# Row scores of the first sequence inside the projections, normalisation on ScalarE, one engine for the combination, four tokens to a partition

### Which function is being tuned?

```python
x = x + attn(layernorm(x))          # q, k, v = y @ W.T + b; softmax(q k / sqrt(8)) v, then @ Wo.T + bo
x = x + ffn(layernorm(x))
# ffn(y): shared = gelu(y @ Wfc_s + bfc_s) @ Wproj_s + bproj_s
#         p, i = top_k(softmax(y @ Wr), 2); p = p / sum(p)
#         routed = sum over the two experts e of p_e * (gelu(y @ Wfc[e] + bfc[e]) @ Wproj[e] + bproj[e])
#         return shared + routed
```

### What does the change do?

Seven of eight first normalisations move from VectorE to ScalarE (with a shift from GpSimd); v's bias is added later by GpSimd; q and k are split straight from PSUM. Row scores and maxima of the first sequence's first two groups are issued between the projections of sequences 4 to 7. Eleven matmuls on zeros run before the first weights are awaited. A partition holds four neighbouring tokens, so each partition's part of x, results and output is one run in memory. GpSimd's bias additions move into the first sequence's attention, sixteen fills of padding rows become one, and VectorE combines all eight sequences.

```diff
-        XNT_ACT = (1, 2, 3)
+        ROWS_FROM, ROWS_EACH, MX_AT = 4, ((0, 1, 1), (1, 1, 2), (1, 1, 2), (1, 1, 2)), 10
+        N_SCR, N_ZERO, N_WARM = 3, 3, 11
-        ORDER = [... "r0 s4 r1 r4 s5 r5 r6 s6 r7 s7".split()]
+        ORDER = [... "r0 r1 s4 r2 r3 s5 r4 r5 r6 s6 r7 s7".split()]
 ...
         def _(sp):
-            by_tile = x.rearrange("(n p) c -> p n c", p=P)
+            by_seq = x.rearrange("(b p n) c -> p b (n c)", p=P, n=NT)
 ...
-            for n in range(E):
-                sp.dma_start(to[:, :, 0:C], zero_sb[:, :, :]).then_inc(s_fill, 16)
-                    sp.dma_start(to[:, :, C:ROW].bitcast(u32), dump_sb[:, E + n, :, :]).then_inc(s_fill, 16)
+            def fill_slots():
+                sp.wait_ge(s_fillrows, 2)
+                sp.dma_start(to, y2s[1].rearrange("p n k c -> p (n k) c")).then_inc(s_fill, 16)
 ...
         def _(pool):
-            pool.wait_ge(s_gate, 3)
-            pool.wait_ge(s_mix, EARLY)
-            for n, b in enumerate(BY_POOL):
-                nc.gpsimd.tensor_tensor(r, r, gates, ALU.mult).then_inc(s_partp, 1)
-                nc.gpsimd.tensor_tensor(r[:, :, 0, :], r[:, :, 0, :], r[:, :, 1, :], ALU.add).then_inc(s_partp, 1)
-                nc.gpsimd.tensor_tensor(x_sb[:, some, :], x_sb[:, some, :], r[:, :, 0, :], ALU.add).then_inc(s_finp, 1)
 ...
         def _(act):
+            copy_xnT(0)
+            normalise(1)
+            for b in range(B):
+                first_part(b, 0)
+                if b + 1 < B:
+                    copy_xnT(b + 1)
+                first_part(b, 1)
+                if b + 2 < B:
+                    normalise(b + 2)
+                if b >= ROWS_FROM:
+                    store_v(b)
+                if b == B - 1:
+                    max_out(0, 0)
+                second_part(b, 0)
+                second_part(b, 1)
 ...
         def _(dve):
+            for b in range(B):
+                if len(first_rows(b, 1)):
+                    first_max(b, 0)
+                take_rest(b, 0)
+                first_max(b, 1)
+                take_rest(b, 1)
+                if b < ROWS_FROM:
+                    store_v(b)
+                if b in (0, 2):
+                    ln1_stats(3 + b // 2)
+                    ln1_moments(3 + b // 2)
+                first_max(b, 2 if len(first_rows(b, 1)) else 0)
+            for n in range(sum(sum(each) for each in ROWS_EACH), 2 * PAIRS):
+                row_max(n // PAIRS, n % PAIRS, n // PAIRS)
 ...
         def _(pe):
+            for n in range(N_WARM):
+                nc.tensor.matmul(ps[:, BK_M, :], mx_parts[:, :], q_op[0][:, 0, :], start=True, stop=True)
             pe.wait_ge(s_w1st, 16 * N_W1ST)
 ...
+            def first_scores(pair):
+                if pair == 0:
+                    pe.wait_ge(s_rest, 2 * ROWS_FROM)
+                for a in (2 * pair, 2 * pair + 1):
+                    row_scores(0, a // (J * NT), a % (J * NT))
+                if pair == MX_AT:
+                    pe.wait_ge(s_idbf, 1)
+                    pe.wait_ge(s_v, B - 1)
+                    max_rows(0, 0)
+            transpose_x(0)
+            for b in range(B):
+                project(b, 0)
+                if b + 1 < B:
+                    transpose_x(b + 1)
+                if len(first_rows(b, 1)):
+                    for n in first_rows(b, 0):
+                        first_scores(n)
+                project(b, 1)
+                for n in first_rows(b, 1):
+                    first_scores(n)
+                project_v(b)
+                for n in first_rows(b, 2 if len(first_rows(b, 1)) else 0):
+                    first_scores(n)
+            for n in range(sum(sum(each) for each in ROWS_EACH), J * NT):
+                first_scores(n)
```

More of the change, by code:

```diff
@@ L232, in block_kernel @@
         TILE_PARTS = (slice(0, 2 * NT), slice(2 * NT, B * NT))
-        N_WFFN = 2 * NE + 2
-        N_SCR = 3
+        N_WFFN = 2 * NE + 1
+        N_SCR, N_ZERO, N_WARM = 3, 3, 11
         N_ROUTE = 9
         N_LD = 6
-        XNT_ACT = (1, 2, 3)
+        ROWS_FROM, ROWS_EACH, MX_AT = 4, ((0, 1, 1), (1, 1, 2), (1, 1, 2), (1, 1, 2)), 10
+        BK_X = 0
+        LN1_SEQS = ((0,), (1,), (2, 3), (4, 5), (6, 7))
+        LN1_TILES = [slice(NT * some[0], NT * (some[-1] + 1)) for some in LN1_SEQS]
+        LN1_OF = [n for n, some in enumerate(LN1_SEQS) for _ in some]
         UP0, DN0 = 0, 4
@@ L251, in block_kernel, with q_bank, k_bank, v_bank @@
         SCORE_BANKS, LATE_BANKS = (7, 0, 1), (7, 0, 1, 2, 3)
+        def q_bank(b):
+            return 2 + b % 2 if b < ROWS_FROM else 1
+        def k_bank(b):
+            return 4 + b % 2 if b < ROWS_FROM else 6
+        def v_bank(b):
+            return BK_M if b < B - 1 else BK_X
+        def first_rows(b, place):
+            if b < ROWS_FROM or place >= len(ROWS_EACH[b - ROWS_FROM]):
+                return range(0)
+            n = sum(sum(each) for each in ROWS_EACH[:b - ROWS_FROM]) + sum(ROWS_EACH[b - ROWS_FROM][:place])
+            return range(n, n + ROWS_EACH[b - ROWS_FROM][place])
         def yt_step(b):
@@ L298, in block_kernel @@
         LAST_RSTD = 4
-        BY_DVE = tuple(b for b in range(B) if b not in BY_POOL)
-        ORDER = [("shared" if c == "s" else "routed", int(b)) for c, b in "r0 s4 r1 r4 s5 r5 r6 s6 r7 s7".split()]
+        ORDER = [("shared" if c == "s" else "routed", int(b)) for c, b in "r0 r1 s4 r2 r3 s5 r4 r5 r6 s6 r7 s7".split()]
         block = ctx.enter_context(nc.Block())
@@ L308, in _ @@
         def _(sp):
-            by_tile = x.rearrange("(n p) c -> p n c", p=P)
-            first, others = TILE_PARTS
-            sp.dma_start(x_sb[:, first, :], by_tile[:, first, :]).then_inc(s_x[0], 16)
+            by_seq = x.rearrange("(b p n) c -> p b (n c)", p=P, n=NT)
+            x_rows = x_sb.rearrange("p (b n) c -> p b (n c)", n=NT)
+            for n, some in enumerate((slice(0, 1), slice(1, 2))):
+                sp.dma_start(x_rows[:, some, :], by_seq[:, some, :]).then_inc(s_x[n], 16)
             for dst, src in ((id_sb, ident), (wq_sb, WqT), (wk_sb, WkT)):
@@ L359, in _ @@
                 store_parts(b, b % DEEP)
[L360 to L362 removed]
+                if b == 0:
                     load_group(0, 0)
[L364 to L373, removed]
[L374 to L378 removed]
+                elif b < 3:
+                    load_group(0, b)
+                elif b == B - 2:
+                    load_shift(0, 0)
+            def fill_slots():
+                sp.wait_ge(s_fillrows, 2)
+                to = slots[E * REGION:E * REGION + E * TR, :].rearrange("(e p) c -> p e c", p=P)
+                sp.dma_start(to, y2s[1].rearrange("p n k c -> p (n k) c")).then_inc(s_fill, 16)
             def load_experts(hg):
                 if hg == 0:
[L384 removed]
+                    sp.dma_start(b2_sb[:, :, :], b2.partition_broadcast(P)).then_inc(s_b2, 16)
                     sp.dma_start(b1_sb[:, :, :], b1).then_inc(s_wffn, 16)
@@ L456, in _, with max_split @@
         def _(pool):
-            def zero_scores(hg):
-                for op in (q_op, k_op):
-                    nc.gpsimd.memset(op[hg][:, :, :].bitcast(f32), 0.0).then_inc(s_const, 1)
             def ln1_rstd(n):
-                some = slice(2 * NT * n, 2 * NT * (n + 1))
+                some = LN1_TILES[n]
                 pool.wait_ge(s_ve, n + 1)
                 nc.gpsimd.tensor_tensor(rstd[:, some], var_eps[:, some], neg_half[:, some], ALU.pow).then_inc(s_rstd, 1)
+                if n > 0:
+                    pool.wait_ge(s_rstd, n + 1)
+                    nc.gpsimd.tensor_tensor(neg_shift1[:, some], neg_mean1[:, some], rstd[:, some], ALU.mult).then_inc(s_nshift, 1)
+            def max_split(g):
+                m = mx[:, g % 2, :]
+                pool.wait_ge(s_max, (g + 1) * (J * NT // 2))
+                wait(pool, s_mxTp, g)
+                nc.gpsimd.tensor_copy(mx_parts[:, 0:J * NT], m).then_inc(s_ms, 1)
+                pool.wait_ge(s_ms, g + 1)
+                nc.gpsimd.tensor_tensor(mx_parts[:, J * NT:2 * J * NT], m, mx_parts[:, 0:J * NT], ALU.subtract).then_inc(s_msp, 1)
             def third_parts(b):
@@ L607, in _, with add_bias, prepare_tables @@
             gather_v(0, 1)
[L608 to L616, removed]
-                nc.gpsimd.tensor_tensor(sl, sl, bo_sb[:, :].unsqueeze(1).to_broadcast([P, NT, C]), ALU.add).then_inc(s_xbo, 1)
-            pool.wait_ge(s_route, 16 * N_ROUTE)
-            nc.gpsimd.tensor_copy(fill_sb[:, :, :, C:ROW].bitcast(u32), dump_sb[:, 0:E, :, :]).then_inc(s_fillrows, 1)
+            def add_bias(b):
+                if b == 0:
+                    pool.wait_ge(s_xnv, 1)
+                    pool.wait_ge(s_xn, B - 1)
+                sl = x_sb[:, b * NT:(b + 1) * NT, :]
+                nc.gpsimd.tensor_tensor(sl, sl, bo_sb[:, :].unsqueeze(1).to_broadcast([P, NT, C]), ALU.add).then_inc(s_xbo, 1)
+            def prepare_tables():
+                nc.gpsimd.memset(fill_sb[:, :, :, 0:C], 0.0).then_inc(s_pad, 1)
```

(153 more changed lines are left out.)

168 lines of the change are left out of this document (67 added, 101 removed).

### What did one profiled run look like?

One profiled execution on the slowest core, in us unless ns is written; L12 is line 12 of the kernel. 1 busy time (PEld: TensorE's weight loads), 2 busy tenths in 40 slices (PEclk: granted clock), 3 DMA queues, 4 the chain that ended last, 5 costly groups with the idle time before them and its releaser, 6 DMA issues.

```text
span 644.7 us, 21587 instructions
## 1 busy us (share of the span) xinstructions
PE 600.4 (93%) x8072; PEld 410.9 (64%) x8072; DVE 522.2 (81%) x1092; ACT 449.2 (70%) x945; POOL 286.9 (45%) x478
## 2 busy tenths in 40 slices
PE   0877798999999999999999999999989999999996
PEld 0432154666555566575565565545789999999965
DVE  5999897999999999998998998933747777777568
ACT  0774186988988888888898888887335656565541
POOL 6774700013443452551451542535645555555640
PEclk9997598999999999999999999999999999999998
DMA  6179475622222231221312212100322222222184
GB/s 164 20 258 281 111 202 130 178 52 70 54 69 72 58 85 47 77 73 40 100 49 57 87 48 75 34 3 26 71 50 75 68 73 69 69 65 71 45 280 116
DMA packets 55052, 57.62 MB, mean 89 GB/s; under 512 B 15434, under 2 KB 45002, under 8 KB 54970
## 3 DMA queue, kind: packets, MB, share of 16 engines
q1 hardware_dynamic: 50650, 47.59, 27.6%
q0 software_dynamic: 4320, 8.89, 4.2%
HBM read 35.76 MB, written 20.42 MB: 87 GB/s over the span
## 4 chain that ended last, share of the span: by engine, by line
PE 77%; DVE 13%; DMA 3%; issue 2%; POOL 2%; ACT 1%; SPq 0%; DVEq 0%; POOLq 0%; ACTq 0%
PE ps L1333 17%; PE ps L1305 16%; PE ps L1348 16%; PE ps L1521 10%; PE ps L1509 10%; DVE mx L944 3%; DVE xn L894 3%; DVE x_sb L1247 3%; POOL slots L597 2%; DMA q_op<-mxT 2%; PE ps L1461 1%; PE ps L1367 1%; PE ps L1499 1%; PE ps L1470 1%; PE ps L1384 1%
## 5 line engine op out<-in xcount | busy, mean ns | idle before, releaser
L944 DVE TENSOR_REDUCE mx<-ps 128x2 f32<-128x1024 f32 x256 | 307.3, 1213 | 31.0 <-PE ps L1305 24.7
L786 ACT ACTIVATE probs<-ps 128x512 f32<-128x512 f32 x512 | 298.1, 599 | 42.3 <-PE ps L1333 22.8
L1333 PE MATMUL ps<-q_op,k_op 128*32 128x512 bf16 x2048 | 206.2, 384 | 6.9 <-DVE tab_e L1048 3.0
L1305 PE MATMUL ps<-k_op,q_op 96*32 96x512 bf16 x2048 | 168.5, 397 | 4.3 <-DVE mx L944 3.2
L1348 PE MATMUL ps<-probs,v_op 128*32 128x256 f32 x2048 | 160.5, 380 | 0.0
L840 ACT ACTIVATE probs<-ps,b_cur 128x128 f32<-128x128 f32 x284 | 80.9, 368 | 61.4 <-PE ps L1509 61.4
L1305 PEld LDWEIGHTS ps<-k_op,q_op 96*32 96x32 bf16 x2048 | 63.0, 98 | 62.2 <-DVE mx L944 22.4
L674 POOL DMA_INDIRECT results<-rest,row_id x71 | 71.7, 1009 | 68.5 <-DVE rest L1187 50.0
L1333 PEld LDWEIGHTS ps<-q_op,k_op 128*32 128x32 bf16 x2048 | 64.3, 96 | 53.1 <-DVE tab_e L1048 3.9
L1348 PEld LDWEIGHTS ps<-probs,v_op 128*32 128x32 f32 x2048 | 70.8, 110 | 40.1 <-issue 0.7
L597 POOL DMA_INDIRECT slots<-route_sb,slot_u x64 | 64.3, 1005 | 49.0 <-ACT probs L786 41.2
(11 more groups left out here) (160 smaller groups left out, 574.5 us busy)
## 6 DMA issues: line engine op xcount, KB each, us to landing
q_op<-q_scr SPq DMA_DIRECT2D x96, 96.0 KB
k_op<-k_scr SPq DMA_DIRECT2D x96, 96.0 KB
w_sb<-in_W SPq DMA_DIRECT2D x18, 256.0 KB, 4.3
probs<-slots SPq DMA_DIRECT2D x71, 64.5 KB, 1.8
q_scr<-probs SPq DMA_DIRECT2D x8, 384.0 KB, 2.6
k_scr<-probs SPq DMA_DIRECT2D x8, 384.0 KB, 3.3
k_scr<-probs SPq DMA_DIRECT2D x8, 256.0 KB, 3.8
probs<-results SPq DMA_DIRECT2D x4, 512.0 KB, 5.3
```

The source lines that it names most:

```text
L786: nc.scalar.activation(probs[:, i, j, :], ps[:, BANK["key", b, hg, s], :], ACT.Exp, scale=float(D) ** -0.5).then_inc(s_exp, 1)
L944: nc.vector.reduce_max(mx[:, slot % 2, 2 * p:2 * p + 2], ps[:, bank:bank + 2, :], AX.X).then_inc(s_max, 1)
L1305: last = nc.tensor.matmul(ps[c, BK_A + a % 4, :], q_op[hg][0:SH, j, P * i + c.start:P * i + c.stop], k_op[hg][0:SH, j, :], start=True, sto ...
L1333: last = nc.tensor.matmul(ps[c, bank, :], k_op[hg][:, j, P * i + c.start:P * i + c.stop], q_op[hg][:, j, :], start=True, stop=True)
```

### How long did it take before?

| what | value |
|---|---|
| time, median of three runs | 644.42 us |
| profiled execution: own time, span | 646.54 us, 644.7 us |
| busy: PE, DVE, ACT, POOL | 600.4, 522.2, 449.2, 286.9 us |
| granted TensorE clock, whole span (1.00 is 2.4 GHz) | 0.976 |
| DVE busy, and clock, 16 to 48 us | 31.68 of 32 us, 1.00 |
| PE busy, and clock, 48 to 64 us | 11.32 of 16 us, 0.81 |
| PE busy, and clock, 64 to 80 us | 11.93 of 16 us, 0.50 |
| PE busy, 80 to 160 and 160 to 400 us | 77.55 of 80, 239.92 of 240 us |
| ScalarE means in the head: first part L710, bfloat16 copy L714, second part L719, transposed copy L703 | 687 (q) and 670 (k), 630, 615, 578 ns |
| ScalarE, 128x128 activation L840 | 368 ns |
| VectorE, addition of the shared expert L1119 | 690 ns |
| first combine by VectorE starts, last addition to x ends | 617.92 us, 641.94 us |

### What was predicted before the run?

VectorE was taken to set the pace before attention, with TensorE full from there to about 400 us. Sum: 644.4 - 19 - 3 - 2.5 = 620 us, between 611 and 631 us.

### Faster or slower?

Run time went down by 3.5%.

The changed kernel takes 620.94 us, the median of ten runs (618.0 to 625.36), against 643.94 us before (641.55 to 646.45): the ratio is 0.9645, 95% interval 0.9617 to 0.9674, so 22.9 us are gained (643.94 x 0.0355). The forecast was 620 us.

The account below looks back on a forecast made before the run.

Parts of the forecast that it names:

- VectorE's pace in the mixed sequences: Projections, late sequences: VectorE needs about 5.8 us each (two remainders, 3.5 maxima); early sequences: ScalarE needs about 4.7 us each.
- The start of attention: After the projections end near 54 us and two maxima follow, key scores start near 58 us, 19 us earlier.
- 3 us from a shorter wait for shift rows and less half clock: Start of attention: half clock around 64 to 80 us and the 6.50 us shift-row wait shrink, gaining 3 us.
- 2.5 us at the end: Kernel's end: eight combines by VectorE alone take 18.4 us, four shared additions 2.8 us; about 2.5 us are gained.
- The way to slower: Mixed stage leaves TensorE gaps, clock halves, key scores start near 88 us, time near 652 us; slower had chance 0.05.

### Why was the prediction right?

The measured cause: in the head of the kernel before VectorE set the pace (busy 31.68 of 32 us from 16 to 48 us), and the change took its costliest work away (seven normalisations) and put the row maxima, which had followed the projections, into its gaps. With both steps undone together 14.9 of the 22.9 us are lost; with either alone 11.0 or 11.5 us. The gaps show why these do not add up: in the last four sequences VectorE waited 11.3 us for ScalarE with only the mixing undone, and 4.3 us with both undone; the mixing is worth 11.0 us in the first case and 3.4 us (14.9 less 11.5) in the second.

VectorE alone at the combination is worth 3.3 us more, and a wait that was moved on the way 3.0 us. If the three add up, which no run tested, they make 21.2 of 22.9 us. The split straight from PSUM, the first load in parts and the late bias of v were not undone alone; with both main steps undone the maxima still started 3.6 us earlier than before (52.74 against 56.37 us). The forecast of 620 us met 620.94 us, with these steps:

- **VectorE's pace in the mixed sequences.** Two remainders and 3.5 maxima were to take 5.8 us; the trace has 5.85 us with four maxima in the sequence. Early sequences were put at 4.7 us for ScalarE (the means it names add up to 4.6); from the first remainder of the first to that of the fifth (14.09 to 32.23 us) they take 4.5 us each. The sizes are right. That VectorE alone held the mixed sequences is not shown: from 32 to 48 us TensorE was as full (15.62 of 16 us, VectorE 15.24), and the chain of waits runs through TensorE for most of 30.6 to 44.8 us.
- **The start of attention.** It was forecast for 58 us, 19 us earlier, and came at 55.43 us in the trace, 21.7 us earlier. The step that failed let key scores wait for the last two maxima. The change had moved a wait for constants, which VectorE sets behind them, away from that place; with the wait alone put back key scores started at 59.1 us and 3.0 us were lost. Another execution with the same head started them at 57.2 us, so a trace places this start to about 2 us.
- **3 us from a shorter wait for shift rows and less half clock.** Not shown. The 6.50 us that the forecast named is the time of the transfer; TensorE itself waited 2.26 us for it before and 0.61 us in the changed kernel's trace, where the stretch of attention is 3.7 us shorter (359.6 against 363.3 us). Three more kernels with the maxima among the projections waited 0.81 to 1.46 us and took 359.5 to 360.0 us there. The two with the maxima back behind the projections waited 2.31 and 2.50 us and took 363.2 and 361.0 us. But one that differs from the changed kernel only in the combination, long after, waited 2.38 us, fell to half clock behind it and took 363.1 us. So the short wait goes with the change in most traces, yet the stretch also varies by some 3.6 us between executions with the same instructions, and one trace of the kernel before can't say what is usual there. The 3 us stay open. Less half clock at the start of attention was not the gain: the clock fell again in the changed kernel (0.58 in 56 to 60 us), and without the early products, at 1.00, the stretch took 359.5 us, no less.
- **Luck in the sum.** The moved wait, which the forecast missed, gained about what the 3 us of the last step would have. The traces' terms (21.7, 3.7 and 3.15 us) add up to more than the 22.9 us between the medians, since the traced executions lie at opposite ends of their ranges. That the sum came within 1 us of the time is in part luck.
- **2.5 us at the end.** By the traces 3.15 us (34.4 to 31.25 us), by the run with GpSimd's combination put back 3.3 us (the forecast's own figures, 641.9 less 639.1 us, make 2.8). Right in mechanism: beside GpSimd one combine of VectorE took 9.48 us before and 9.91 us in that run, alone 2.3 us. The Trainium skill, "GPSIMD Engine Reference", section "1. Specifications", says that GpSimd's SBUF interface is shared with VectorE and contended by instructions with two SBUF inputs or in a two-port mode. The trace agrees: the combine has two SBUF inputs.
- **The way to slower.** The mixed stage was feared to leave TensorE at half clock. From 32 to 48 us it was busy 15.62 of 16 us at a clock of 1.00.

One thing was taken too simply. The normalisation on VectorE was priced by its mean of 795 ns, as if that were its work. With GpSimd idle, or at work on 8 elements a partition, a tile took 0.28 us; in the kernel before and in the one that puts the normalisations back on VectorE it was longer only beside GpSimd's larger operations. In the latter, four tiles took 1.11 us in one place and 3.99 us in another, and the run lost 8.0 us in the four early sequences, where VectorE seemed to have room, and 1.0 us in the mixed ones. Part of the 8.0 us is the order: 3.9 us are lost before the first remainder, behind two more sequences' normalisations and a wait of 1.82 us for GpSimd. The remainders, which have one operand in PSUM, took 0.73 to 0.75 us in the changed kernel and with the normalisations put back. The Trainium skill, "VectorE: DVE Perf Modes", sections "The perf-mode tier table" and "Why PSUM operands drop a tier", says that a float32 `tensor_scalar` on SBUF data runs in a doubled mode, that this mode takes both SBUF read ports, and that a PSUM operand rules it out. The trace agrees in which of the two suffers.

Eleven early products bought nothing: without them the kernel took 617.96 us (ratio 0.9619, against 0.9645). What the layout of four tokens to a partition is worth was not tried alone; undoing the combination with the layout kept removes the whole gain of the tail.

### What carries over to other kernels?

Where one engine paces a stage and another work of its own can only start behind that stage, look for gaps to place it in, and first make the gaps: the two steps here are worth 11 us each alone and 15 us together, not 22. Price an instruction of VectorE by its time with GpSimd quiet and ask what GpSimd does beside it; moving the instruction to ScalarE can gain more than its own work (here seven times 1.1 us alone, against 9.0 us by the trace and 11.5 us by the times, a part of it from the order). Before a gain of 3 us in one stretch is credited to a change, look at that stretch in other kernels which have the same instructions there.

### What did the runs show of the hardware?

- Clock: with eleven products on zeros from 2.74 to 6.6 us, the granted clock of the changed kernel still fell to 0.69 in 20 to 24 us and to 0.58 in 56 to 60 us; without them it stood at 1.00 in both, with TensorE busy about as little in 16 to 20 us (2.11 and 2.09 us). All six kernels with the early products show 0.79 to 0.89 from 16 to 32 us; the kernel before, which has none, shows 1.00. Early work made the first product pair faster (1.13 against 2.07 us) and did not keep the clock up. The Trainium skill, "TensorE: Matmul & The Clock Gate", section "What's actually happening", says that the slow clock is the default and activity releases it. The length of the first product pair agrees; the granted clock in the profile does not show it, for it reads 1.00 from 8 to 12 us in both kernels. Why the clock fell later only behind the early products is open.
- Transfers: the transfer of the first shift rows took 4.87 us in the changed kernel and 6.64 us in a kernel with the same instructions up to there.
- VectorE beside GpSimd: eight weighted additions take 2.3 us alone and 9.5 to 9.9 us beside GpSimd's multiplications and additions; four float32 tiles with a scalar 1.1 us alone and up to 4.0 us.
- ScalarE: four 128x128 tiles with scale and bias for each partition take 1.65 us from SBUF, 0.41 us each, where the forecast took 0.37 us from the activation out of PSUM.
